# Adapter projection with high and low weights in one 128-column operand, and a sum afterwards

### Which function is being tuned?

```python
h = gelu(jnp.einsum('ecd,edf->ecf', buf, w1) + b1[:, None, :])
y = jnp.einsum('ecf,efd->ecd', h, w2) + b2[:, None, :]
a = jnp.einsum('ecr,erd->ecd', gelu(jnp.einsum('ecd,edr->ecr', buf, wd)), wu)
y = y + a
...
sh = gelu(xt @ sw1 + sb1) @ sw2 + sb2
sh = sh + gelu(xt @ swd) @ swu
out = out + 0.2 * sh
```

### What was edited?

High and low down weights stand in one tile of 128 columns: three copies of the high ones and one of the low. Two matmuls for each half of the contraction (high data, low data) fill 128 rows, so that the fourth product, low by low, is computed too. Rows 96 to 127 then hold the low part's product. ScalarE copies them three times to ad_sum, VectorE adds rows 0 to 95, and GELU reads the sum. The GELU and the split of the adapter move to later places in the orders of ScalarE and VectorE.

```diff
+            def rest_copy(body, n):
+                eng.wait_ge(g1_full, body * NG + NG)
+                for i in range(3):
+                    a.activation(ad_sum[RANK * i:RANK * i + RANK, 0:n], ps[MH % 3][AP3:P, 0:n], ACT.Copy).then_inc(rest_copied, 1)
+
+            def adapter_gelu(body, n, dst):
+                eng.wait_ge(rest_added, body + 1)
+                if not isinstance(body, int) or body:
+                    eng.wait_ge(h_split, body * NG)
+                a.activation(dst, ad_sum[:, 0:n], ACT.Gelu).then_inc(gelu_done, 1)
...
-            gelu_groups(0, range(8, NG), S, shared_bias)
+            rest_copy(0, S)
             logits_copy(2)
             expert_hi(0, 0)
+            adapter_gelu(0, S, h32[MH][0:AP3, 0:S])
             expert_hi(0, 1)
-            gelu_groups(1, range(NG), S, shared_bias)
+            gelu_groups(1, range(MH), S, shared_bias)
+            rest_copy(1, S)
             down_hi(0)
+            adapter_gelu(1, S, h32[MH][0:AP3, 0:S])
...
-                gelu_groups(body, range(6, NG), SLOTS, bexp[par])
+                gelu_groups(body, range(6, MH), SLOTS, bexp[par])
+                rest_copy(body, SLOTS)
                 if not first:
                     results(e - 1, 1 - par, sent)
                 if not last:
                     expert_hi(e + 1, 0)
+                adapter_gelu(body, SLOTS, h32[MH][0:AP3, 0:SLOTS])
+                if not last:
                     expert_hi(e + 1, 1)
                     down_hi(e + 1)
                     rows_hi(e + 1, 1 - par)
...
-            gelu_tail(range(2, NG))
+            gelu_tail(range(2, MH))
+            rest_copy(TAIL, S2)
+            adapter_gelu(TAIL, S2, tail_h32(MH))
...
+            def adapter_down(body, n, down, mh, ml):
+                eng.wait_ge(gelu_done, body * NG + MH - 2)
+                pairs = []
+                for k in range(KD):
+                    st = down[:, k, :, :].rearrange("p a r -> p (a r)")
+                    pairs += [(st, mh(k)), (st, ml(k))]
+                mm(ps[MH % 3][:, 0:n], pairs).then_inc(g1_full, 1)
...
+            def add_rest(body, n):
+                eng.wait_ge(rest_copied, 3 * body + 3)
+                v.tensor_tensor(ad_sum[:, 0:n], ps[MH % 3][0:AP3, 0:n], ad_sum[:, 0:n], ALU.add).then_inc(rest_added, 1)
...
-            split_groups(0, range(7, NG), S)
+            split_groups(0, range(7, MH), S)
+            add_rest(0, S)
             choose(2)
+            split_groups(0, range(MH, NG), S)
             add_shared(0, 0, [0])
...
-            split_groups(1, range(NG), S)
+            split_groups(1, range(MH), S)
+            add_rest(1, S)
...
             expert_low(0, 0)
             expert_low(0, 1)
+            split_groups(1, range(MH, NG), S)
             down_low(0)
...
-                low(dn_lo[:, :, :, :], down_copies(), dn_hi[:, :, :, :]).then_inc(ad_lo, 1)
+                low(dn[:, :, 3, :], raw_ad[:, 0:KD * RANK].rearrange("p (k r) -> p k r", k=KD), dn[:, :, 0, :]).then_inc(ad_lo, 1)
...
-                split_groups(body, range(6, NG), SLOTS)
+                split_groups(body, range(6, MH), SLOTS)
+                add_rest(body, SLOTS)
                 if not last:
                     expert_low(e + 1, 0)
+                split_groups(body, [MH], SLOTS)
+                if not last:
                     down_low(e + 1)
                     expert_low(e + 1, 1)
                     rows_low(e + 1)
...
                 for m in range(NG):
                     g0 = TAIL * NG + m
+                    if m == MH:
+                        add_rest(TAIL, S2)
                     eng.wait_ge(gelu_done, g0 + 1)
```

More of the change, by code:

```diff
@@ L142, in build_program @@
         sw_lo = [sb(f"sw_lo{q}", [P, CH], F32R) for q in range(4)]
-        sdn_hi = sb("sdn_hi", [P, KD, 3, RANK], F32R)
-        sdn_lo = sb("sdn_lo", [P, KD, 3, RANK], F32R)
+        sdn = sb("sdn", [P, KD, 4, RANK], F32R)
+        ad_sum = sb("ad_sum", [AP3, S2], F32)
         sup = sb("sup", [AP3, D], F32R)
@@ L212, in build_program @@
         ew_lo = [sb(f"ew_lo{q}", [P, CH], F32R, ffn) for q in range(4)]
-        dn_hi = sb("dn_hi", [P, KD, 3, RANK], F32R, ffn)
-        dn_lo = sb("dn_lo", [P, KD, 3, RANK], F32R, ffn)
+        dn = sb("dn", [P, KD, 4, RANK], F32R, ffn)
         up = sb("up", [AP3, D], F32R, ffn)
@@ L255, in build_program @@
         ad_ld, ad_hi, ad_lo = sem("ad_ld"), sem("ad_hi"), sem("ad_lo")
+        rest_copied, rest_added = sem("rest_copied"), sem("rest_added")
         bias_ld = [sem(f"bias_ld{i}") for i in range(2)]
@@ L706, in gelu_groups @@
                         eng.wait_ge(h_split, g0 - NG + 1)
[L707 to L711, removed]
+                    a.activation(h32[m][:, 0:n], ps[m % 3][:, 0:n], ACT.Gelu,
+                                 bias=bias[:, m:m + 1]).then_inc(gelu_done, 1)
             shared_bias = bcol[:, 0:NB]
@@ L751, in _ @@
                     eng.wait_ge(ad_ld, 16)
-                    a.activation(sdn_hi[:, :, :, :], down_copies(), ACT.Copy).then_inc(ad_hi, 1)
+                    a.activation(sdn[:, :, 0:3, :], down_copies(), ACT.Copy).then_inc(ad_hi, 1)
                     a.activation(sup[:, :], raw_ad[0:AP3, KD * RANK:AD], ACT.Copy).then_inc(ad_hi, 1)
@@ L782, in down_hi @@
                 eng.wait_ge(ad_ld, 16 * e + 32)
-                a.activation(dn_hi[:, :, :, :], down_copies(), ACT.Copy).then_inc(ad_hi, 1)
+                a.activation(dn[:, :, 0:3, :], down_copies(), ACT.Copy).then_inc(ad_hi, 1)
             def up_hi(e):
@@ L855, in gelu_tail @@
                         eng.wait_ge(w_lo[m // 2], E + 1)
[L856 to L861, removed]
+                    a.activation(tail_h32(m), ps[m % 3][:, :], ACT.Gelu, bias=shared_bias[:, m:m + 1]).then_inc(gelu_done, 1)
             gelu_tail(range(2))
             results(E - 1, 1, 16 * ST * 3)
-            gelu_tail(range(2, NG))
+            gelu_tail(range(2, MH))
+            rest_copy(TAIL, S2)
+            adapter_gelu(TAIL, S2, tail_h32(MH))
         @block.tensor
@@ L1137, in _, with hidden @@
             places(0)
-            def hidden(body, ms, n, wh, wl, dh, dl, mh, ml):
+            def adapter_down(body, n, down, mh, ml):
[5 more added lines that the diff above has]
+                mm(ps[MH % 3][:, 0:n], pairs).then_inc(g1_full, 1)
+            def hidden(body, ms, n, wh, wl, down, mh, ml):
                 for m in ms:
@@ L1147, in hidden @@
                         eng.wait_ge(gelu_done, g0 - 2)
+                    if m == MH:
+                        adapter_down(body, n, down, mh, ml)
+                        continue
                     pairs = []
                     for k in range(KD):
[L1150 to L1157, removed]
+                        c = k * 512 + (m % 4) * P
+                        pairs += split3(wh[m // 4][:, c:c + P], wl[m // 4][:, c:c + P], mh(k), ml(k))
+                    mm(ps[m % 3][:, 0:n], pairs).then_inc(g1_full, 1)
             def shared_hidden(body, c, ms):
-                hidden(body, ms, S, sw_hi, sw_lo, sdn_hi, sdn_lo,
+                hidden(body, ms, S, sw_hi, sw_lo, sdn,
                        lambda k: xt_hi[:, k, S * c:S * c + S], lambda k: xt_lo[:, k, S * c:S * c + S])
@@ L1246, in expert @@
                 body = e + FIRST
-                half = lambda ms: hidden(body, ms, SLOTS, ew_hi, ew_lo, dn_hi, dn_lo,
+                half = lambda ms: hidden(body, ms, SLOTS, ew_hi, ew_lo, dn,
                                          lambda k: xe_hi[:, k, :], lambda k: xe_lo[:, k, :])
@@ L1283, in tail_hidden @@
             def tail_hidden(ms):
-                hidden(TAIL, ms, S2, sw_hi, sw_lo, sdn_hi, sdn_lo,
+                hidden(TAIL, ms, S2, sw_hi, sw_lo, sdn,
                        lambda k: xt_hi[:, k, S2:2 * S2], lambda k: xt_lo[:, k, S2:2 * S2])
@@ L1514, in _ @@
                     eng.wait_ge(ad_hi, 2)
-                    low(sdn_lo[:, :, :, :], down_copies(), sdn_hi[:, :, :, :]).then_inc(ad_lo, 1)
+                    low(sdn[:, :, 3, :], raw_ad[:, 0:KD * RANK].rearrange("p (k r) -> p k r", k=KD), sdn[:, :, 0, :]).then_inc(ad_lo, 1)
                     v.tensor_tensor(sup[2 * RANK:AP3, :], raw_ad[2 * RANK:AP3, KD * RANK:AD], sup[2 * RANK:AP3, :],
```

### Where does the old version spend its time?

One profiled execution on the slowest core, in us unless ns is written; L12 is line 12 of the kernel. 1 busy time (PEld: TensorE's weight loads), 2 busy tenths in 40 slices (PEclk: granted clock), 3 DMA queues, 4 the chain that ended last, 5 costly groups with the idle time before them and its releaser, 6 DMA issues.

```text
span 283.5 us, 6033 instructions
## 1 busy us (share of the span) xinstructions
PE 265.8 (94%) x2084; PEld 254.8 (90%) x2084; DVE 213.2 (75%) x514; ACT 171.5 (61%) x340; POOL 91.8 (32%) x121
## 2 busy tenths in 40 slices
PE   6969698998889959999999999999999999999996
PEld 5869698987768959999999999999999999998895
DVE  2676876897668875988779595978959687854875
ACT  4677757777775352748386774948677584815500
POOL 1256365078075755700004031050402204051200
PEclk9979999999999989999999999999999999999999
DMA  7950389502022212170836629093562905010464
GB/s 225 353 224 2 113 247 355 183 1 99 1 76 93 95 38 74 55 239 3 252 117 182 214 83 305 17 285 127 180 211 65 343 1 193 3 33 0 121 219 148
DMA packets 27094, 39.53 MB, mean 139 GB/s; under 512 B 6671, under 2 KB 20518, under 8 KB 27072
## 3 DMA queue, kind: packets, MB, share of 16 engines
q1 hardware_dynamic: 24736, 35.10, 38.9%
q0 software_dynamic: 1920, 3.86, 3.9%
q10 hardware_dynamic: 416, 0.27, 0.3%
HBM read 29.58 MB, written 10.52 MB: 141 GB/s over the span
## 4 chain that ended last, share of the span: by engine, by line
PE 77%; DVE 8%; ACT 7%; DMA 5%; issue 2%; SPq 0%; POOL 0%; DVEq 0%; POOLq 0%
PE bank L875 68%; DMA ctx_sb<-in_ctx 4%; PE bank L1236 2%; PE bank L898 2%; PE bank L1222 2%; DMA raw<-in_attw 1%; ACT rows L619 1%; DVE h_hi L1540 1%; PE bank L980 1%; PE bank L965 1%; PE bank L1275 1%; DVE stats L1342 1%; ACT kf_hi L653 1%; DVE xt_lo L1338 1%; DVE kf_lo L1374 1%
## 5 line engine op out<-in xcount | busy, mean ns | idle before, releaser
L580 POOL DMA_INDIRECT ybuf<-yw,to_row x24 | 27.1, 1129 | 71.1 <-ACT yw L818 66.2
L1338 DVE TENSOR_TENSOR ew_lo<-raw,ew_hi 128x1024 fp32r<-128x1024 f32 (+1 forms) x40 | 44.6, 1117 | 0.5
L1540 DVE CAST h_hi<-h_all 128x320 fp32r<-128x320 f32 (+1 forms) x80 | 27.4, 343 | 23.3 <-ACT h_all L708 23.0
L1338 DVE TENSOR_TENSOR h_lo<-h_all,h_hi 128x320 fp32r<-128x320 f32 (+1 forms) x80 | 40.2, 503 | 2.7
L875 PE MATMUL bank<-h_hi,ew_hi 128*128 128x320 f32 x128 | 40.7, 318 | 0.0
L875 PE MATMUL bank<-xe_hi,ew_hi 128*128 128x320 f32 x128 | 39.8, 311 | 0.0
L875 PE MATMUL bank<-xe_hi,ew_lo 128*128 128x320 f32 x128 | 39.6, 309 | 0.0
L875 PE MATMUL bank<-h_lo,ew_hi 128*128 128x320 f32 x128 | 39.6, 309 | 0.0
L875 PE MATMUL bank<-h_hi,ew_lo 128*128 128x320 f32 x128 | 39.6, 309 | 0.0
L875 PE MATMUL bank<-xe_lo,ew_hi 128*128 128x320 f32 x128 | 39.6, 309 | 0.0
L708 ACT ACTIVATE h_all<-bank,bexp 128x320 f32<-128x320 f32 x64 | 31.9, 530 | 9.1 <-PE bank L875 4.5
(11 more groups left out here) (227 smaller groups left out, 748.2 us busy)
## 6 DMA issues: line engine op xcount, KB each, us to landing
raw<-in_wch SPq DMA_DIRECT2D x36, 512.0 KB, 5.3
xbuf<-pre SPq DMA_DIRECT2D x1, 2580.0 KB, 11.7
ybuf<-pre SPq DMA_DIRECT2D x1, 2048.0 KB, 16.4
yk<-ybuf SPq DMA_DIRECT2D x4, 512.0 KB, 5.7
xg<-xbuf SPq DMA_DIRECT2D x8, 224.0 KB, 3.8
raw<-in_attw SPq DMA_DIRECT2D x6, 256.0 KB, 5.4
raw_ad<-in_adw SPq DMA_DIRECT2D x9, 160.0 KB, 2.2
res<-in_x SPq DMA_DIRECT2D x4, 256.0 KB, 6.8
```

What stands on the lines that cost most here:

```text
L580: g.indirect_dma_start(out=ybuf, out_offset=bass.IndirectOffsetOnAxis(ap=idx, axis=0), in_=yw[par][0:n, j, :], in_offset=None, bounds_chec ...
L1338: return v.tensor_tensor(dst, src, hi, ALU.subtract)
L1540: v.tensor_copy(h_hi[:, m, 0:n], src[:, 0:n]).then_inc(h_hi_done, 1)
```

### What were the times without the change?

| | |
|---|---|
| median of 3 runs | 286.83 us (284.49 to 287.5) |
| profiled execution | 285.48 us |
| its span | 283.5 us |
| TensorE busy | 265.8 us (94%) |
| VectorE busy | 213.2 us (75%) |
| ScalarE busy | 171.5 us (61%) |
| chain that ended last | PE 77%, DVE 8%, ACT 7%, DMA 5% |

### What happened to the run time?

The edit cost 1.7% of the run time.

The changed kernel took 290.89 us (median of 4 runs, 290.37 to 292.11), the kernel before beside it 287.16 us (284.49 to 289.58). The ratio is 1.0167, with a 95% interval of 1.0086 to 1.0248: slower, though whether by more than 2% stays open. Ratios here leave out slow executions, those more than 1.5% above the fastest of their kernel; they are the 289.58 us here, of the kernel before, and one of 293.63 us in the second experiment.

What follows compares the result with a forecast made beforehand. TensorE was taken to bound the expert stage, one 320-column matmul every 0.145 us. Experts -1.6, seam +2.5, first shared body +0.7, tail +0.9 and clock +0.3 summed to +2.8, so 289.6 us, range 286.3 to 292.5.

Steps and rivals of the forecast that it cites:

- the place of the adapter's split in the second shared body: Seam into the experts: 2.36 us of ew_lo and the sum now stand ahead of the adapter's split: +2.5 us.
- The tail: After the experts: copies, sum, GELU, cast and low part in a row end near 272.5; TensorE took a_st at 271.66: +0.9 us.
- The term that was too small: Tail: the copies on ScalarE take about 1.3 us of the row that starts at 268.5.
- The experts gained less than their matmuls freed: Eight experts: two matmuls fewer free 0.29 us each, of which 0.2 is counted as gained: -1.6 us.
- VectorE's slack of 0.66 us: Experts: xe_lo ends 0.66 us before TensorE's next expert; sum (0.45), smaller low part (0.15 back), earlier TensorE nearly use it up.
- One step: First shared body: the adapter's split moves behind the third routing choice, starting its last operation at 108.95; a_st taken at 109.13: +0.7 us.
- The prediction's way to the other side: h_lo at 117.38 takes its usual time, the seam costs under 1 us, all experts give 0.29: about 286.3 us.
- a lower clock after the longer wait at the seam: Seam: 256-column matmuls 0.21 us apart instead of 0.12 after idling may cost another 0.5 us; +0.3 in the sum.
- three terms that were each too favourable: Seam +2.5 us, experts -1.6 us and tail +0.9 us.
- two that did not show: First shared body, later split: +0.7 us; seam, lower clock after the longer wait: +0.3 us.

Runs made afterwards that it cites:

- the second experiment: New form of the adapter in the second shared body alone, in the changed kernel's order, against the kernel before: 290.15 us, ratio 1.0151 (1.0103 to 1.0198).

### Why was the prediction right?

The prediction said 289.6 us, slower by about 1%, since the experts gain less than the two adapters around them lose. The changed kernel took 290.89 us against 287.16 (ratio 1.0167, 1.0086 to 1.0248).

**The main cause is the place of the adapter's split in the second shared body, at the seam to the experts.** There the changed kernel puts VectorE's two conversions of expert weights (ew_lo, 2.34 us) ahead of the split of the adapter's result. TensorE takes that result (a_st) in the middle of the body's second products. Before, it came at once; now it waited 2.63 us, and the way from its first use in the first shared body to this point took 14.58 us instead of 11.84. With the new form in this body alone the way took 14.44 us and the kernel was slower, by a ratio of 1.0151 (1.0103 to 1.0198). With everything changed but the split put ahead of ew_lo, the wait was 0.93 us, the way 12.83 us, and the ratio 1.0105 (1.0061 to 1.0149). The prediction had this as +2.5 us; it was +2.7.

**The tail (shared tokens 512 to 1023) was predicted right in kind, too small in size.** The prediction put copies, sum, GELU, cast and low part in a row and counted +0.9 us. Measured was +1.4 (29.10 us from the last expert's output to the end, against 27.69; 29.08 with the new form in the tail alone). The term that was too small is the copies: 1.3 us assumed, 1.82 measured for three copies of 32 rows and 512 columns. One of them takes 0.6 us, as long as a GELU of 96 rows and 512 columns (0.60): on ScalarE a tile with a third of the rows is not cheaper. "ScalarE: Activation LUTs" of the Trainium skill, section "What ACT_TABLE_LOAD costs", gives 186 ns + 0.833 ns per column for an activation with immediate scale and bias, and the same rate for every function, which makes an estimate of 0.61 us for 512 columns; the trace agrees with 0.59 us for a copy and 0.60 for the GELU of the kernel before.

**The experts gained less than their matmuls freed, as predicted.** The two matmuls that each expert saves free 0.29 us. The prediction counted 0.2, or -1.6 in all, because VectorE's slack of 0.66 us, between the end of the next expert's low rows (xe_lo) and TensorE's first weight load for it, would be nearly used up. It was used up entirely: in the changed kernel that gap is 0.22 or 0.23 us before six of seven experts, the time that the hand-over takes when TensorE stands waiting. So 0.22 of the 0.66 us was never slack. The experts gave 1.04 us in the changed kernel and 1.21 us with the new form in the experts alone. The periods between experts scattered from 16.2 to 16.9 us in both, where 16.51 was usual before. The order was to blame, not the added work. With only the experts changed and the next expert's rows converted ahead of its second weight chunk, every period from the first expert to the seventh was 16.2 us, the experts gave 2.59 us, and the ratio to the kernel before was 0.9894 (0.9825 to 0.9962). Without that order it was 0.9985 (0.9925 to 1.0044). These two intervals overlap; what separates the orders is the experts' stage, 132.25 us against 133.63.

**One step was wrong: the first shared body.** The prediction counted +0.7 us there, since the adapter's split moved behind the third routing choice. The profile of the changed kernel lists no wait for it: the split ended at 111.86 us, and TensorE took its result at 111.92, since it had been at half clock up to 111.1. With the split at the seam put back ahead of ew_lo, TensorE was at the full clock again by 109.1, and here the wait was 0.18 us. The way from the transposes to this point was 1.1 us longer than before because of the clock. Two kernels that leave this body as it was, and ran at half clock for 5.7 and about 6 us there, took 9.87 and 9.99 us for it; the changed kernel, with 5.7 us at half clock, took 9.94. Two others, with under 3 us at half clock, took 8.65 and 8.58. With the split at the seam put back it was 9.13 us, against 8.84 in the kernel before, both with a little over 3 us at half clock: what the later split costs here is about 0.3 us at most.

**Two smaller points.** The prediction's way to the other side needed one h_lo on VectorE (the low part of a hidden group), 2.22 us in the trace before instead of 0.43, to be an accident of that execution. It came again in every profile of this case, with 2.22 to 2.24 us at the same place. Each time it spans a sum of 128x512 on GpSimd and ends 0.3 us behind it; in the trace before:

```profile
117.38 2.22 DVE L1338 TENSOR_TENSOR h_lo<-h_all,h_hi 128x256 fp32r<-128x256 f32 x1
...
118.01 1.30 POOL L487 TENSOR_TENSOR res<-res,brow 128x512 f32<-128x512 f32 x1
```

That the one holds up the other is likely but not shown, as no run moves the sum. The prediction also allowed 0.3 us for a lower clock after the longer wait at the seam. The profile of the changed kernel shows the full clock there. The one with the new form in the second shared body alone shows the half clock, from 127.04 to about 132.4 us.

**The sum.** Seam, experts and tail together made 2.74 - 1.04 + 1.41 = +3.1 us, where the prediction had 2.5 - 1.6 + 0.9 = +1.8. Its total of +2.8 came near the measured +3.7 between the medians (+4.1 without the 289.58 us of the kernel before, which the ratio leaves out) in part by luck: the +0.7 for the first shared body and the +0.3 for the clock, which did not show as such, made up for three terms that were each too favourable. The difference between the two profiles is larger, 5.9 us. Of the other 2.8 us, 1.1 are the clock in the first shared body. Another 1.1 lie between 81 and 89 us, where TensorE ran at half clock from 80.9 to 83.9 us and in the trace before did not. The first of these rows is of the kernel before, the second of the changed one; the share of the full clock stands behind the five busy times:

```profile
80.00:85.00 5.00, 4.71 (x32) 3.54 (x33) 3.09 (x9) 3.89 (x7) 3.25 (x2) 1.00 0.34 108
80.00:85.00 5.00, 4.45 (x22) 2.84 (x20) 2.20 (x6) 2.72 (x8) 2.38 (x2) 0.66 0.32 104
```

The last 0.6 us came earlier still, from a cause that was not followed. Whether a part of the difference between the medians comes from more half-clock time caused by the longer waits stays open; the runs don't settle it.

### What carries over to other kernels?

A change that removes work from the busiest engine and adds a hand-over elsewhere is decided at the seams: look for the places where the consumer took the old result at once, and see what now stands ahead of it in the producer's fixed order. In the steady part, compare the time freed with the slack of the engine that feeds the next round, and put what the next round needs first ahead of what it needs later. Here three copies of 32 rows cost ScalarE as much as three operations on 96 rows would; count them by columns. Where a sum of terms comes out right, check each term: here two that did not show covered for three that were too favourable.

### What did the runs show of the hardware?

**After the same idle time the half clock lasted 3 us or 6.** In all seven profiles of this case (the two kernels and five variants) TensorE sat idle for 1.8 to 2.0 us near 103 to 106 us and then, in six of them at once and in the variant with the split put ahead of ew_lo from 105.6 us, ran matmuls of 256 columns at a pace of 0.21 us, which is the 1.2 GHz level; at 2.4 GHz the pace is 0.12. In the trace before it rose again at 106.87, in the changed kernel only at 111.1. In the variant with only the experts changed and xe_lo first, whose first shared body is that of the kernel before, it rose at about 110.4:

```profile
105.00:110.00 5.00, 5.00 (x25) 4.57 (x24) 2.69 (x16) 2.27 (x3) 3.19 (x3) 0.50 0.15 53
110.00:115.00 5.00, 5.00 (x48) 4.95 (x48) 2.42 (x14) 0.76 (x2) 1.30 (x2) 0.96 0.15 53
```

These are windows of that variant: the length, the busy time of PE, PEld, DVE, ACT and POOL (GpSimd), then the granted clock as a share of the full one, and the DMA engines' busy share and GB/s. Between 105 and 110 us TensorE is busy all the time and gets half the clock, 25 matmuls in 5 us where the next window has 48. "TensorE: Matmul & The Clock Gate" of the Trainium skill, section "Wait — 56ns, not 53.3ns?", says that a matmul of N columns starts N / 1.2 GHz after the last one at the low clock. That is an estimate of 0.213 us here, and the trace agrees with 0.21.

**The same wait can leave the clock high or low.** A wait of 2.63 us at the seam was followed by the full clock in the changed kernel and by the half clock in the kernel with the new form in the second shared body alone. There the way from a_st to the first matmul of the first expert took 6.25 us (127.04 to 133.29) against 3.79 us (120.97 to 124.76) before. In that one execution, the longest of its kernel's four, the wait thus cost nearly twice its length. How often that happens is not known.
